# Global attention: the product of outputs and inverses moved from VectorE to GpSimd

### What does this kernel compute?

```python
attn = jnp.einsum('bhqd,bhkd->bhqk', q, k) / math.sqrt(HD)
attn = attn + slopes[None, :, None, None] * rel[None, None, :, :]
attn = jax.nn.softmax(attn, axis=-1)
out = jnp.einsum('bhqk,bhkd->bhqd', attn, v)
out = out.transpose(0, 2, 1, 3).reshape(b, l, H * HD)
return out @ Wo
x = x + ga * _L0_attn_ref(h, ...)
```

### What was edited?

The product of a pair's outputs with the inverses is one operation of 128 x 1024 on GpSimd, in the same odd heads, behind its second sum (that of step 2). The last pair's product stands behind GpSimd's statistics for the first four tiles, where VectorE's four quarters stood behind the residuals of these tiles. The waits on `o_done` count one product for each pair.

```diff
@@ sync: spread_inverse
-                        need(sp, o_done, QUARTERS * (i // 2))
+                        need(sp, o_done, i // 2)
                         sp.dma_start(inv_wide[HD * s:HD * s + HD, :], inv_d[s].partition_broadcast(HD)).then_inc(inv_in, 16)
@@ gpsimd
+                    def divide(j):
+
+                        need(pool, inv_in, 32 * (j + 1))
+                        need(pool, o_taken, 4 * (j + 1))
+                        o = OT[:, j // PAIRS, j % PAIRS, :, :].rearrange("p t c -> p (t c)")
+                        pool.tensor_tensor(o, o, inv_wide, ALU.mult).then_inc(o_done, 1)
+
                     def head(i):
...
                             pool.tensor_tensor(sum_p[:, s, :], first, E[:, k % 4, :], ALU.add)\
                                 .then_inc(sum_p_done, 1)
+                            if n == 1 and i >= 3 and i % 2 == 1:
+                                divide((i - 3) // 2)
...
                     for t in range(EARLY):
                         second_rstd(pool, t)
+                    divide(HEADS // 2 - 1)
@@ vector
-                    def divide(j, n):
-
-                        need(dve, inv_in, 32 * (j + 1))
-                        need(dve, o_taken, 4 * (j + 1))
-                        cols_ = slice(n * (N // QUARTERS), (n + 1) * (N // QUARTERS))
-                        o = OT[:, j // PAIRS, j % PAIRS, :, :].rearrange("p t c -> p (t c)")[:, cols_]
-                        dve.tensor_tensor(o, o, inv_wide[:, cols_], ALU.mult).then_inc(o_done, 1)
-
                     def head(i):
...
-                            if 1 <= k <= QUARTERS and i % 2 == 1 and i > 1:
-                                divide((i - 3) // 2, k - 1)
...
                     for t in range(EARLY):
                         residual(dve, t)
-                    for n in range(QUARTERS):
-                        divide(HEADS // 2 - 1, n)
@@ tensor
-                    pe.wait_ge(o_done, QUARTERS * PAIRS)
+                    pe.wait_ge(o_done, PAIRS)
```

More of the change, by code:

```diff
@@ L660, in adaln_block @@
             NP, ND = len(POOL_SUMS), len(DVE_SUMS) - 1
-            QUARTERS = 4
             def scores(s):
```

### What does the profiler show before the change?

How to read it: one execution, slowest core, us unless ns; L and a number is a source line. 1 busy time by engine, 2 the same in 40 slices (tenths; PEclk the granted TensorE clock), 3 DMA queues, 4 the chain that set the end, 5 groups by cost and what they waited for, 6 DMA issues and landing times. The chain is left out here.

```text
span 1158.3 us, 23136 instructions
## 1 busy us (share of the span) xinstructions
PE 1078.5 (93%) x8352; PEld 664.7 (57%) x8352; DVE 901.1 (78%) x1586; ACT 637.0 (55%) x1000; POOL 721.4 (62%) x526
## 2 busy tenths in 40 slices
PE   6884899999999999999999999769999898999988
PEld 4452454555555455455555545736777795777678
DVE  6995767777877788777887765669999589888867
ACT  2442365566666556665666664036666455666544
POOL 3662266657666665666666576699986337666526
PEclk8996699999999999999999999969999999999999
DMA  8899421514235133342243100201111100111101
GB/s 256 273 278 346 95 65 38 119 43 107 52 68 120 38 87 71 74 105 53 68 90 74 38 20 20 92 9 30 33 34 41 26 2 19 32 32 33 39 19 36
DMA packets 83457, 89.03 MB, mean 77 GB/s; under 512 B 32740, under 2 KB 66064, under 8 KB 83344
## 3 DMA queue, kind: packets, MB, share of 16 engines
q1 hardware_dynamic: 83344, 87.55, 30.1%
HBM read 53.57 MB, written 24.25 MB: 67 GB/s over the span
## 5 line engine op out<-in xcount | busy, mean ns | idle before, releaser
L825 DVE CUSTOM_DVE_ANT_0 junk<-psum,alibi 128x1024 bf16<-128x1024 f32 x256 | 312.5, 1221 | 135.0 <-PE psum L892 126.0
L797 ACT ACTIVATE E<-psum,keybias_sb 128x1024 f32<-128x1024 f32 x256 | 274.8, 1113 | 179.4 <-PE psum L916 166.2
L734 POOL TENSOR_TENSOR xpos_sb<-xpos_sb,E 128x1024 f32<-128x1024 f32 x96 | 231.3, 2409 | 128.0 <-ACT E L797 123.5
L928 PE MATMUL psum<-E,V 128*64 128x512 f32 x1024 | 248.7, 607 | 0.0
L892 PE MATMUL psum<-KH,QH 64*128 64x512 f32 x512 | 121.4, 470 | 15.2 <-DVE M L825 7.6
L928 PEld LDWEIGHTS psum<-E,V 128*64 128x64 f32 x1024 | 62.2, 136 | 117.7 <-issue 111.8
L738 POOL TENSOR_TENSOR xpos_sb<-xpos_sb 128x1024 f32<-128x1024 f32 x32 | 76.1, 2377 | 69.3 <-DVE xpos_sb L835 69.3
L892 PEld LDWEIGHTS psum<-KH,QH 64*128 64x128 f32 x512 | 49.8, 191 | 110.3 <-DVE M L825 93.6
L916 PE MATMUL psum<-QH,KH 64*128 64x512 f32 x512 | 102.4, 396 | 0.7 <-DVE M L825 0.7
L916 PE MATMUL psum<-QL,KH 64*128 64x512 f32 x512 | 101.6, 392 | 0.0
L916 PE MATMUL psum<-QH,KL 64*128 64x512 f32 x512 | 101.4, 392 | 0.0
(11 more groups left out here) (148 smaller groups left out, 2057.2 us busy)
## 6 DMA issues: line engine op xcount, KB each, us to landing
QH<-qa_scratch SPq DMA_DIRECT2D x64, 256.0 KB, 4.7
qa_scratch<-tH SPq DMA_DIRECT2D x8, 1024.0 KB, 5.5
qa_scratch<-tL SPq DMA_DIRECT2D x8, 1024.0 KB, 7.8
QL<-qa_scratch SPq DMA_DIRECT2D x64, 128.0 KB, 4.9
XF<-inverse_scratch SPq DMA_DIRECT2D x32, 256.0 KB, 3.6
vp_att<-v_att SPq DMA_DIRECT2D x64, 128.0 KB, 2.3
KH<-k_scratch SPq DMA_DIRECT2D x16, 256.0 KB, 3.9
KL<-k_scratch SPq DMA_DIRECT2D x16, 256.0 KB, 5.1
```

The lines of the kernel that those rows point to most:

```text
L734: pool.tensor_tensor(sum_p[:, s, :], first, E[:, k % 4, :], ALU.add)\
L797: act.activation(E[:, k % 4, :], scores(k % 2), ACT.Exp, bias=kb).then_inc(exp_done, 1)
L825: dve.tensor_tensor_reduce(junk[:, :], banks(max_bank(i, k), 2), alibi[:, s, :], -1.0, BIG, ALU.add, ALU.min, M[:, s, k:k + 1]).then_inc(m ...
L928: last = pe.matmul(banks(6 + i % 2)[HD * ch:HD * ch + HD, :], V[:, g, k, :], E[:, k % 4, ch * 512:(ch + 1) * 512], start=(k == 0), stop=(k ...
```

### What were the times without the change?

| | |
|---|---|
| median of 3 runs | 1158.15 us |
| profiled execution | 1160.06 us, span 1158.3 us |
| granted TensorE clock | 0.97 of full speed in the mean |
| PE busy | 1078.5 us (93%) |
| DVE busy | 901.1 us (78%) |
| POOL busy | 721.4 us (62%) |
| ACT busy | 637.0 us (55%) |
| quarter products on DVE (L849) | 64, 80.8 us, 1271 ns each |
| sums on POOL (L734, L738) | 160, 2377 to 2409 ns each |

### What was predicted before the run?

TensorE was taken to set the pace in the global attention. From 1158.15 us, 4.5 us less for the odd heads and 1.0 us more for the open end gave 1154.7 us, range 1152.0 to 1158.4.

### What happened to the run time?

Run time stayed within half a per cent, down by 0.22%.

The changed kernel takes 1155.72 us (1154.42 to 1157.88, 22 runs) against 1158.22 us before (1156.53 to 1159.58, 22 runs). The ratio is 0.9978, 95% interval 0.9972 to 0.9983: 2.5 us less, between 2.0 and 3.2 us. The profiled execution took 1155.70 us with a span of 1153.9 us.

A forecast was written before the change was run, and what follows sets the result against it.

The forecast's parts named there:

- A head's gain: Global attention, 15 odd heads: without quarters each loses 0.31 to 0.45 us, 4.7 to 6.8 us in all, taken as 4.5.
- the long stretch of two steps: In a head with quarter products, two steps last 4.69 or 4.83 us once, against 4.38 us undisturbed; the excess should go.
- the discount to 4.5 us: Odd heads' total: the low end of 4.7 to 6.8 us, about 4.5 us, since other stretches are long at times without quarters.
- The upper 0.45 us: Upper end of the gain for each odd head, from the stretch of 4.83 us (453.40 to 458.23) against 4.38 us.
- the long stretch without a quarter: The stretch from 443.51 to 448.20 in the attention, long without a quarter, cited for taking the low end of the gain.
- GpSimd's slack: In odd heads a product of about 2.4 us pushes GpSimd's next sum by 0.8 us; the delay dies within the head.
- The open end: End of the attention: TensorE waits for the last product, 2.4 us on GpSimd against 1.43 us on VectorE; 1.0 us lost.
- this meeting of two sums: GpSimd's displaced sum runs into VectorE's: 0.4 us in 15 heads, no gain, with the open end 1165 us; slower 0.08.

### Why was the prediction right, and where its steps missed?

The predicted time was 1154.7 us, in a range of 1152.0 to 1158.4 us; measured were 1155.72 us, with before at 1158.22 us. The direction held. Of the 3.5 us forecast 2.5 us came.

**The main cause.** Before the change the odd heads took 18.6 us and the even ones 18.3 us, because VectorE's quarter products, two inputs in SBUF each, were held while GpSimd ran its sums: a quarter started inside a sum ended 0.28 or 0.29 us behind it, after 1.1 to 2.6 us, where the same quarter took 0.41 us with GpSimd idle. That made a maximum late, and TensorE, which sets the pace, waited for it 0.47 us in the head read closely; each of the 14 odd heads from 3 to 29 became 0.3 us longer. With the products on GpSimd, where they fill its idle time between two sums, the heads 3 to 30 fall from 514.55 to 510.19 us: 4.4 us gained. Of these 0.5 us are lost again in the last head and 1.1 us at the end of the attention, where the last product now stands open on GpSimd. What shows that the hold and not VectorE's work was the cost: with the products left on VectorE and two of the four quarters moved to the step in which GpSimd idles (where one stood already), the heads take 510.19 us as well, and the kernel 1153.83 us. The Trainium skill says the same in "SBUF — State Buffer", section "SBUF: two separate sides": the port pair that VectorE and GpSimd share is an exclusive lock, held for a whole instruction, and a VectorE operation with two SBUF inputs needs it against a GpSimd operation that reads SBUF. The traces agree, with the constant 0.28 or 0.29 us behind the sum's end in all 45 such quarters of the first trace, while the maxima, with one input in SBUF and one in PSUM, take 1.21 to 1.23 us.

**A head's gain.** It was forecast that the long stretch of two steps would lose its 0.31 to 0.45 us and that this makes about 4.5 us. It fell from 4.69 to 4.38 us, and the sum was 4.4 us: right in size, with some luck, for 15 heads of 0.31 us would have been 4.7 us, and the discount to 4.5 us was made for other disturbances and not for the last head. The upper 0.45 us and the long stretch without a quarter both came from head 17 of the first trace, in which DMAs were late (see the sum below): its stretches of 4.83 and 4.69 us took 4.71 and 4.39 us in a second trace of the same kernel. The forecast also gave each quarter 1.24 us; in the same head they took 2.12, 1.46, 0.41 and 1.24 us, though each is the same work. The forecast blamed the quarter of step 4, which with its maximum filled a whole step. The second trace of the kernel before puts the delay earlier: TensorE waits 0.47 us for a maximum at 416.12, before that quarter starts at 417.81; what held it was the quarter of step 2. The run with moved quarters moved both, so it doesn't part them; the order in time does.

**GpSimd's slack.** It was forecast that the product would push the sum behind it by 0.8 us and that this would die within the head. Measured from the exponential of step 4, the sum starts 1.74 us behind it instead of 1.19, 0.55 us later, and 1.45 us of idle time still follow before the next sum. With the products of 15 pairs left out altogether heads 3 to 30 take the same 510.19 us: right for 14 products.

**The step that failed** is that the forecast counted 15 odd heads alike. In the last head no maxima are taken, its steps are shorter (3.92 us for two), and it had no long stretch to lose: it took 15.85 us before. There GpSimd's sum, pushed behind the product, met VectorE's sum, which took 3.48 us instead of 2.50, and the head takes 16.32 us: 0.47 us lost. Without the products of the first 15 pairs it takes 15.85 us again. The forecast had named this meeting of two sums as the way to a slower kernel, in 15 heads; it was at work in one.

**The open end.** 1.0 us was forecast for the last product, alone on the path at 2.4 us instead of 1.43. The projection with its gap takes 31.26 us against 30.18: 1.1 us, right. With the last pair alone put back on VectorE the gap falls from 1.41 to 0.35 us and the time to 1154.53 us.

**The sum.** -4.36 + 0.47 + 1.08 = -2.81 us against the second trace of the kernel before, and measured were 2.0 to 3.2 us less. Its first trace gives -4.70 + 0.47 + 0.77 = -3.46 us, since it held two delays of its own: head 17 took 19.09 us, where VectorE waited 1.26 us for the denominators' DMA and 0.54 us for the inverses', and the gap in the projection was 0.64 us. In a second trace head 17 took 18.62 us and the gap was 0.32 us. The account is not closed to better than about 1 us. Behind the projection the two traces of the kernel before took 411.66 us, the changed kernel 410.76 us and the three other changed kernels 409.6 to 411.3 us, all four a little less; no run shows why, and the granted clock there was 0.97 or 0.98. Ahead of the heads two traces of one and the same kernel differ by 1.0 us.

### What carries over to other kernels?

Where VectorE and GpSimd both work on SBUF, read a VectorE operation's duration against GpSimd's timeline: if its end keeps a fixed distance from GpSimd's ends, much of its duration is a wait and its place is wrong, and moving it by one step can bring as much as moving it to another engine (here more: 1153.83 us against 1155.72 us). When a slow engine takes work over, look separately at the last turns of the loop and at the end: what fits into idle time in the steady state lies open where the steps get shorter or the next stage waits. Take a second trace of the kernel before prior to adding up a small gain: one head with late DMAs in it was worth 0.5 us, where 2.5 us were gained.

### What did the runs show of the hardware?

- Four quarters of 128x256 on VectorE take 1.43 us when GpSimd does nothing, and a single one 2.6 us when it starts just behind the start of a GpSimd sum of 2.4 us. A quarter that starts inside GpSimd's operation ends 0.28 or 0.29 us behind it (45 of 45 in the first trace of the kernel before). The maxima, which read PSUM and one SBUF tensor, take 1.21 to 1.23 us whatever GpSimd does.
- A VectorE sum of 128x1024 that came in the last moment of a GpSimd operation (at 706.11, with the next one recorded from 706.12 on) was held for all of the next one too: 3.48 us, where it takes 1.22 us alone and 2.50 us behind the rest of one sum. In both cases it ends 1.08 us behind the GpSimd sum that held it.
